# Four-layer graph network: three-part bf16 aggregation, segment maxima in two steps, and loads of four places at once

### What does this kernel compute?

```python
# layer 0: mean of the neighbours, dense, relu
agg = segment_sum(x[src], dst); cnt = segment_sum(ones, dst)
x = layernorm(x + relu((agg / max(cnt, 1)) @ W.T + b))
# layer 1: mean of the neighbours, two dense products, row norm, batch norm, relu
mean = segment_sum(x[src], dst) / max(deg, 1)
x = layernorm(x + relu(batchnorm(l2norm(mean @ W_l.T + b_l + x @ W_r.T))))
# layer 2: two attention layers with 8 heads of 32, then an MLP
e = sum(q[dst] * k[src], -1) / sqrt(32)
a = exp(e - segment_max(e, dst)[dst])
h = LN(segment_sum(v[src] * a / segment_sum(a, dst)[dst]) @ Wo + h)
# layer 3: dense, plus sums of z = x @ w1 over the edges in both directions
x = layernorm(x + x @ w0.T + b + pad(segment_sum(z[src2], dst2)))
```

### Which lines change?

- **Aggregation.** The rows gathered are x in three bf16 parts (high, middle, low) that lie in one row of 1,536 bytes; a pair takes three bf16 matmuls into one sum. Two sums in turn take the place of one, the second in the free part of the last count bank. The gathers read their indices from the table without a copy, and their loop is unrolled.
- **The parts** of x are made in `build_tables` and those of x1 in `dense0`, by ScalarE and GpSimd, and stored to DRAM.
- **Loads.** One instruction loads the places or bins of four pairs (two at a batch's edges) into registers.
- **Segment maxima.** Scores are turned once a batch to 64 rows (pair and head) of 128 edges. The maxima of each row's first and last segment are found, chained over the pairs on 8 partitions, and brought back as the start values of two scans on 64 partitions. Masks for this are made in `build_tables`.
- **Neighbour sums.** The columns of counts come by ordinary DMA, ScalarE converts them, TensorE transposes them, and VectorE adds them in seven pieces.

The core of the diff:

```diff
+            for n in range(5):
+                part = x_parts[:, n % 2, :, :].bitcast(BF16)
+                rest = x_rest[:, n % 2, :, :]
+                pool.wait_ge(high_ready, n + 1)
+                if n >= 2:
+                    pool.wait_ge(low_ready, n - 1)
+                pool.tensor_tensor(rest, x_rows(n), part[:, :, 2 * D:3 * D], ALU.subtract).then_inc(rest_ready, 1)
+                pool.wait_ge(middle_ready, n + 1)
+                pool.tensor_tensor(rest, rest, part[:, :, D:2 * D], ALU.subtract).then_inc(last_rest_ready, 1)
...
+                    act.copy(part[:, :, 2 * D:3 * D], x_rows(n)).then_inc(high_ready, 1)
...
+                    act.copy(part[:, :, D:2 * D], rest).then_inc(middle_ready, 1)
+                    act.wait_ge(last_rest_ready, o + 1)
+                    act.copy(part[:, :, 0:D], rest).then_inc(low_ready, 1)
...
+                dve.tensor_tensor_scan(to_last[:, ::-1], fresh[:, 1:P + 1][:, ::-1], fresh[:, 1:P + 1][:, ::-1], 0.0,
+                                       ALU.min, ALU.min)
+                done(dve.tensor_tensor_scan(to_first, fresh[:, 0:P], fresh[:, 0:P], 0.0, ALU.min, ALU.min))
...
+def places(nc, engine, table, k, count, top):
+    return nc.values_load_multi_w_load_instructions(table[0:1, bass.ds(k, count)], engines=[engine],
+                                                    min_val=0, max_val=top)[1]
...
+    FIRST = {0: 2, 2: 4, 6: 2}
...
-        part = t.ps[0][:, 0:cols]
+        def part(j):
+            return t.ps[0][:, 0:cols] if j % 2 == 0 else t.ps[1 + SHARED][:, P:P + cols]
...
-            def step(i, slot):
-                if not isinstance(i, int) or i >= SLOTS:
+            for i in range(NBATCH):
+                slot = i % SLOTS
+                if i >= SLOTS:
                     pool.wait_ge(part_done, (i - SLOTS + 1) * G)
-                pool.tensor_copy(t.index[:, slot, :], t.src_i[:, bass.ds(i * G, G)]).then_inc(index_copied, 1)
-                pool.wait_ge(index_copied, i + 1)
-                pool.sem_inc(index_taken, 1)
                 for j in range(G):
-                    pool.indirect_dma_start(t.rows[:, slot, j, 0:width], None, table,
-                                            bass.IndirectOffsetOnAxis(t.index[:, slot, j:j + 1], 0)
+                    k = i * G + j
+                    pool.indirect_dma_start(t.rows[:, slot, j, 0:3 * width // 2], None, table,
+                                            bass.IndirectOffsetOnAxis(t.src_i[:, k:k + 1], 0)
                                             ).then_inc(gathered[slot], 16)
-            over_batches(pool, step)
         @block.tensor
...
                         pe.wait_ge(onehot_ready, 2 * i + j // HG + 1)
-                    if in_loop(i) or k >= 1:
+                    two_back(pe, added, k)
+                    if j == G - 1:
+                        pe.wait_ge(merged, (i + 1) * len(ON_DVE))
+                    parts = t.rows[:, slot, j, :].bitcast(BF16)
+                    sums = part(j)
+                    pe.matmul(sums, onehot[:, j // HG, j % HG, :], parts[:, 2 * width:2 * width + cols],
+                              start=True, stop=False, skip_group_check=True)
+                    pe.matmul(sums[:, 0:width], onehot[:, j // HG, j % HG, :], parts[:, width:2 * width],
+                              start=False, stop=False, skip_group_check=True)
+                    pe.matmul(sums[:, 0:width], onehot[:, j // HG, j % HG, :], parts[:, 0:width],
+                              start=False, stop=True, skip_group_check=True).then_inc(part_done, 1)
+                    if j < 5:
+                        count(i, slot, j)
+                    if j == G - 2:
                         pe.wait_ge(added, k)
-                    pe.matmul(part, onehot[:, j // HG, j % HG, :], t.rows[:, slot, j, 0:cols],
-                              start=True, stop=True, skip_group_check=True).then_inc(part_done, 1)
-                    if j < NC:
-                        count(i, slot, j)
...
-                    if not isinstance(k, int) or k >= 1:
-                        at = place(k - 1)
-                        add(k - 1, at)
+                    if not isinstance(k, int) or k >= 2:
+                        if j in FIRST:
+                            at = places(nc, mybir.EngineType.DVE, t.acc_at, k - 2, FIRST[j], (NB - 1) * W)
+                            first = j
...
+                if started(b, 4):
+                    o = b - 4
+                    pool.wait_ge(high_ready, o + 1)
...
+                    pool.tensor_tensor(x1_rest[:, o % RING, :], t.x[:, o * D:(o + 1) * D], parts[:, o % RING, 2 * D:3 * D],
+                                       ALU.subtract).then_inc(rest_ready, 1)
+                if started(b, 5):
+                    o = b - 5
+                    pool.wait_ge(middle_ready, o + 1)
+                    pool.tensor_tensor(x1_rest[:, o % RING, :], x1_rest[:, o % RING, :], parts[:, o % RING, D:2 * D],
+                                       ALU.subtract).then_inc(last_rest_ready, 1)
+            for b in range(NB + 5):
+                step(b, b % 2)
...
+                if started(b, 6):
+                    o = b - 6
+                    act.wait_ge(last_rest_ready, o + 1)
+                    act.copy(parts[:, o % RING, 0:D], x1_rest[:, o % RING, :]).then_inc(low_ready, 1)
+                if started(b, 5):
+                    o = b - 5
+                    act.wait_ge(rest_ready, o + 1)
+                    act.copy(parts[:, o % RING, D:2 * D], x1_rest[:, o % RING, :]).then_inc(middle_ready, 1)
+                if started(b, 4):
+                    o = b - 4
+                    act.wait_ge(norm.normed, o + 1)
...
+                    act.copy(parts[:, o % RING, 2 * D:3 * D], t.x[:, o * D:(o + 1) * D]).then_inc(high_ready, 1)
...
+            def turn_scores(b, par):
+                pe.wait_ge(score_ready, (b + 1) * (G // 2))
+                if in_loop(b) or b >= 1:
+                    pe.wait_ge(seg_max_ready, b)
+                pe.sem_inc(waited, 1)
+                pe.transpose(score_rows, scores[:, par, :], t.ident[:, :]).then_inc(score_turned, 1)
+            def turn_ends(b):
+                pe.wait_ge(laid_out_ready, b + 1)
+                pe.sem_inc(waited, 1)
+                pe.matmul(end_rows, own_head[:, :], laid_out[:, :, :].rearrange("p j t -> p (j t)"),
+                          start=True, stop=True).then_inc(ends_turned, 1)
+            def turn_limits(b):
+                pe.wait_ge(full_ready, b + 1)
+                pe.matmul(limit_rows, head_own[:, :, :].rearrange("p j h -> p (j h)"), full_max[:, :],
+                          start=True, stop=True).then_inc(limits_turned, 1)
...
+                mm = pe.transpose(max_cols, seg_max, t.ident[0:GH, 0:GH])
...
+            def own(rows):
+                return own_pair[:, :].unsqueeze(2).to_broadcast([GH, G, 2])
+            def find_ends(b, par):
+                dve.wait_ge(fresh_loaded[par], (b - par) * 16 + 32)
+                dve.wait_ge(score_turned, b + 1)
+                dve.sem_inc(ends_waited, 1)
+                first, last = masks[:, par, P + 1:2 * P + 1], masks[:, par, 2 * P + 1:ROW]
+                dve.tensor_tensor_reduce(unused, score_rows, first, 1.0, -BIG, ALU.add, ALU.max, ends[:, 0:1]
+                                         ).then_inc(ends_found, 1)
+                dve.tensor_tensor_reduce(unused_2, score_rows, last, 1.0, -BIG, ALU.add, ALU.max, ends[:, 1:2]
+                                         ).then_inc(ends_found, 1)
+                dve.wait_ge(ends_found, 2 * (b + 1))
+                if in_loop(b) or b >= 1:
+                    dve.wait_ge(ends_turned, b)
+                dve.tensor_tensor(laid_out[:, :, :], own(2), ends[:, :].unsqueeze(1).to_broadcast([GH, G, 2]),
+                                  ALU.mult).then_inc(laid_out_ready, 1)
+            def chain(b, par):
+                dve.wait_ge(ends_turned, b + 1)
                 if in_loop(b) or b >= 1:
                     dve.wait_ge(max_turned, b)
...
+                    dve.wait_ge(chain_ready, b)
+                start = chain_max[:, 1 - par, 2 * G - 1:2 * G] if in_loop(b) or b >= 1 else -BIG
+                dve.tensor_tensor_scan(chain_max[:, par, :], links[:, par, 0:2 * G], end_rows, start,
+                                       ALU.add, ALU.max).then_inc(chain_ready, 1)
+                dve.wait_ge(chain_ready, b + 1)
+                if in_loop(b) or b >= 1:
+                    dve.wait_ge(limits_turned, b)
+                dve.tensor_tensor_scan(full_max[:, ::-1], links[:, par, 1:2 * G + 1][:, ::-1], chain_max[:, par, ::-1],
+                                       -BIG, ALU.add, ALU.max).then_inc(full_ready, 1)
             def scans(b, par):
...
+                dve.wait_ge(limits_turned, b + 1)
+                dve.tensor_tensor(picked[:, :, :], own(2), limit_rows.rearrange("p (j t) -> p j t", j=G),
+                                  ALU.mult).then_inc(picked_ready, 1)
```

(113 more changed lines are left out.)

231 lines of the change are left out of this document (131 added, 100 removed).

### What does the profiler show before the change?

One profiled execution on the slowest core, in us unless ns is written; L12 is line 12 of the kernel. 1 busy time (PEld: TensorE's weight loads), 2 busy tenths in 40 slices (PEclk: granted clock), 3 DMA queues, 4 the chain that ended last, 5 costly groups with the idle time before them and its releaser, 6 DMA issues. The chain is left out here.

```text
span 4216.3 us, 77285 instructions
## 1 busy us (share of the span) xinstructions
PE 3373.9 (80%) x15062; PEld 2137.3 (51%) x15063; DVE 3101.6 (74%) x6431; ACT 1710.1 (41%) x4220; POOL 1859.1 (44%) x1890
## 2 busy tenths in 40 slices
PE   3999998688888972887888878688888878769797
PEld 2555554344444451755555555465555545449744
DVE  4777776776666637299999999739999999862366
ACT  0677776366666632333333332133333333223201
POOL 1777775377666500255555553025555555300000
PEclk8999999899999996899889898698888898869999
DMA  1444444244444401355444443044444444300294
GB/s 50 154 152 155 158 157 141 72 154 150 143 143 143 138 26 39 113 140 136 128 134 132 126 137 89 18 130 135 132 129 131 131 132 129 87 25 18 58 286 106
DMA packets 244750, 501.57 MB, mean 119 GB/s; under 512 B 113793, under 2 KB 140630, under 8 KB 244502
## 3 DMA queue, kind: packets, MB, share of 16 engines
q0 software_dynamic: 106496, 330.67, 28.8%
q1 hardware_dynamic: 134496, 165.40, 11.6%
q10 hardware_dynamic: 3510, 3.20, 0.2%
HBM read 368.55 MB, written 110.11 MB: 114 GB/s over the span
## 5 line engine op out<-in xcount | busy, mean ns | idle before, releaser
L1322 POOL DMA_INDIRECT rows<-dram_kv,index x832 | 913.4, 1098 | 319.1 <-issue 234.4
L627 PE MATMUL bank<-src_onehot_a,dst_onehot_a 128*128 128x512 fp8e4 (+1 forms) x3640 | 840.8, 362 | 0.0
L1381 PE MATMUL bank<-rows,edge_node 128*128 128x264 f32 x1664 | 631.9, 467 | 129.0 <-DVE acc L1548 128.2
L639 PE MATMUL bank<-rows,onehot_a 128*128 128x257 f32 (+1 forms) x1664 | 542.6, 408 | 153.6 <-DVE acc L733 127.4
L733 DVE TENSOR_TENSOR acc<-bank,acc 128x257 f32 (+1 forms) x832 | 352.7, 424 | 424.5 <-PE bank L639 384.4
L1345 PE MATMUL bank<-queries,node_edge 128*128 x1664 | 613.1, 456 | 48.5 <-DVE s L1466 12.2
L603 POOL DMA_INDIRECT rows<-in_x,index x416 | 450.6, 1083 | 159.4 <-issue 116.2
L627 PEld LDWEIGHTS bank<-src_onehot_a,dst_onehot_a 128*128 128x128 bf16 x3640 | 348.2, 99 | 339.5 <-issue 21.2
L603 POOL DMA_INDIRECT rows<-dram_x,index x416 | 432.3, 1039 | 159.2 <-issue 116.5
L639 PEld LDWEIGHTS bank<-rows,onehot_a 128*128 128x128 f32 x1664 | 289.6, 193 | 342.7 <-DVE acc L733 242.6
L1345 PEld LDWEIGHTS bank<-queries,node_edge 128*128 128x128 f32 x1664 | 315.7, 218 | 242.9 <-issue 218.4
(11 more groups left out here) (254 smaller groups left out, 4591.2 us busy)
## 6 DMA issues: line engine op xcount, KB each, us to landing
dram_edge_counts<-row_counts SPq DMA_DIRECT2D x104, 800.0 KB
rows<-dram_edge_counts SPq DMA_DIRECT2D x25, 800.0 KB, 4.7
rows<-dram_kv,index POOLq DMA_INDIRECT x832
dram_kv<-kv_out SPq DMA_DIRECT2D x50, 260.0 KB, 2.0
rows<-in_x,index POOLq DMA_INDIRECT x416
rows<-dram_x,index POOLq DMA_INDIRECT x416
dram_x<-x SPq DMA_DIRECT2D x50, 128.0 KB, 1.7
fresh<-dram_segment_bias SPq DMA_DIRECT2D x104, 32.0 KB
```

The source lines that it names most:

```text
L627: mm = pe.matmul(counts(c), dst_onehot[:, ring, n, :], src_onehot[:, ring, n, :].bitcast(F8)[:, edges(c)], start=c in ON_DVE and n == 0, s ...
L639: pe.matmul(part, onehot[:, j // HG, j % HG, :], t.rows[:, slot, j, 0:cols], start=True, stop=True, skip_group_check=True).then_inc(part_d ...
L1322: pool.indirect_dma_start(t.rows[:, slot, j, :], None, d.kv, bass.IndirectOffsetOnAxis(t.index[:, slot, j:j + 1], 0)).then_inc(gathered[sl ...
L1381: pe.matmul(t.ps[3 + j % 2][:, 0:W], onehot[:, slot, j, :], t.rows[:, slot, j, 0:W], start=True, stop=True).then_inc(part_done, 1)
```

### How long did it take before?

| | |
|---|---|
| median of 3 runs | 4210.05 us (4208.7 to 4215.41) |
| profiled execution | 4218.31 us, span 4216.3 us |
| TensorE matmuls busy | 3373.9 us (80%) |
| VectorE busy | 3101.6 us (74%) |
| ScalarE busy | 1710.1 us (41%) |
| GpSimd busy | 1859.1 us (44%) |
| mean granted TensorE clock | 0.901 |
| moved by DMA | 501.57 MB, mean 119 GB/s |

### What was expected?

Stages run one after another and are summed; VectorE paces the attention layers, and GpSimd's gathers become the aggregations' limit. 4210 - 205 - 85 + 80 + 15 = 4015 us, between 3915 and 4105.

### Did it help?

Change in run time: +0.5%.

The changed kernel takes 4234.82 us (median of 5 runs, 4231.85 to 4238.24) against 4214.05 us in the same comparison: a ratio of 1.005, with a 95% interval of 1.0036 to 1.0065. It is slightly slower.

What follows compares the result with a forecast made beforehand.

Steps and rivals of the forecast that it cites:

- the scans' replacement: Attention layers: nine short operations, 2.8 us a batch, replace three scans of 4.8 us; -205 us over 104 batches.
- the loads of four pairs at a time: Attention layers: loading places or bins for four pairs at once adds little; no size given.
- The exchanges with TensorE: Rival, attention layers: exchanges eat the scans' whole gain, gathers hold the aggregations; about 4305 us; chance of slower 0.06.
- Neighbour sums: Neighbour-sum stage: transposing DMA goes, 625 transposes of 97 us come on top, some overlapped; +80 us.
- Aggregations: Two aggregations: the index copy's 42 us of waiting a stage disappears, the gathers' own time becomes the limit; -85 us.
- Tables and first dense stage: Tables and first dense stage: the bf16 split and the masks lengthen them a little; guessed +15 us.

### Why was the prediction wrong?

The prediction said 4015 us; the kernel took 4234.82 us, 0.5% more than before.

**The main cause: loads of four register values at a time stop VectorE, and to a lesser part TensorE, in the attention layers, and they ate what the shorter scans saved.** The prediction put the scans' replacement at 2.0 us less a batch, 205 us over 104 batches (208 by its own factors), and said that the loads of four pairs at a time add little. The first half was right: the maxima took 2.5 us of VectorE's time a batch in place of 4.8, 234 us less over both layers. The second half is the step that failed. At the two places in a batch where the loads stand VectorE now idled 213 us, nearly all of it marked issue, in place of 30 us, and before the product with the queries 107 us in place of 78. These two take 212 of the 234 us, and the two attention stretches together shortened by only 19 us. The kernel before with no change but the loads of four took 4406 us, 187 us more than without (one run). The changed kernel with no loads at all in the attention layers (every pair then uses bin 0, so the sums as such are left out) took 3962 us, 273 us less (one run); as the single loads of before are missing there too, this bounds the price of the loads and does not measure that of four against one.

**How a load costs.** One load of four places holds VectorE's queue for 1.4 us: 0.34 us for the load, then register work and a bound assertion for each place. Before, a load of one place took 0.6 us, and in the case read from the trace an operation of 0.67 us ran meanwhile and covered it. A quarter of the load instructions is thus not a quarter of the cost: the register work for each place stays, and it now comes in one piece that no operation there is long enough to cover; 0.92 us stayed open in the case read, behind an operation of 0.69 us. The kernel before showed this price in its queue rows, of which the prediction names none; a cost that is covered appears in no idle column.

The Trainium skill (page "DMA: Bandwidth & Descriptors", section "Latency and other measured facts") gives `tensor_load` a floor of about 600 ns, which the compiler amortizes by unrolling four times by default. The traces here do not bear the floor out for these loads from SBUF: the load itself took 0.31 us for one value and 0.34 us for four. Four at once did amortize the load itself, but not what follows it, the register work for each value.

**The saving itself opened a second gap.** With one load a pair again on both engines the kernel took only 0.9% less than the changed one (a ratio to the kernel before of 0.9961 in place of 1.005): 107 us of idle time moved to behind the new chains of short dependent operations, where a load follows an operation of 0.17 us (0.71 us idle in the median) or of 0.48 us (0.33 us). Moving those two loads of a batch ahead of the chains, behind an operation of 0.68 us, brought 0.9826. The long scans of before had been cover for loads, not only work: 98 of its loads ran under the scan of 2.28 us, with no idle time behind any of them. So loads of one would not have brought the forecast time either.

**The exchanges with TensorE,** which the prediction named as the strongest way to a slower kernel, were not the cause. They are all present in the run without loads that took 3962 us, and after the change VectorE waited for them only some 5 us before the operation that reads the limits.

**Neighbour sums: direction right, size too small.** The prediction took 97 us of transposes, some of it overlapped, as +80 us; measured +111 us. With the old form of this stage alone put back the kernel took 4121 us (one run), 114 us less than the changed one. Nothing was overlapped: TensorE's busy time in the stage rose by 100 us, from 140.5 to 240.7. The rest fits the timeline, in which the transposes of a piece and VectorE's add of 0.69 us that reads them share one bank and alternate: 1.50 us a piece, 9.9 us a block of seven pieces. The term left out this wait; no run gave the transposes a second bank, so its share is argued, not shown.

**Aggregations: mechanism right, the sum near it in part by luck.** The prediction took the 42 us that the gathers of each stage waited for the index copy, -85 us; measured -109 us (-27.5 and -81.2). The rows with 1.5 times the bytes did not hold the gathers: one took 1.047 us, against 1.04 to 1.08 before, while the DMA engines' share rose from 0.47 to 0.65 in the first aggregation. There the time from the first to the last gather fell by 44 us, from 618.9 to 574.8, as foreseen, but the last sum came 17 us later behind the last gather than before (33.8 us after it in place of 17.2). That the second gained more was not foreseen. Before, VectorE had 39.5 us of issue idle there against 0.2 in the first (one such place in the timelines of VectorE and of TensorE):

```profile
1236.21 0.42 DVE L733 TENSOR_TENSOR acc<-bank,acc 128x256 f32 x1 [3.40 <-issue]
1236.69 1.22 PE L639 MATMUL bank<-rows,onehot_a 128*128 128x256 f32 x2 [3.12 <-DVE acc L733]
```

Each of ten such idle times, of 3.4 to 4.1 us, stands behind the branch of VectorE's queue back to the head of its loop: its next instruction began 2.7 to 3.5 us after the branch, against 0.23 to 0.27 us in the first aggregation and in both after the change. TensorE idled 3.1 to 3.9 us each time, and its granted clock averaged 0.95 over the stage against 0.98 in the first; after, it was 0.99 in both. A round of four batches took 53 us against 48. So the change removed a cost that the prediction had not seen. Why the branch was slow in this one stage no run shows.

**Tables and first dense stage:** guessed +15 us, measured +22 and +9.5 us. Neither this nor the aggregations decide the outcome.

So the stages outside the attention layers, -109 + 111 + 32, make about +34 us, and the attention's 19 us and some small gains elsewhere leave it at +14 us in the traces. The range of 3915 to 4105 us was missed because the cost of the loads was set to nothing without a row for it.

### What carries over to other kernels?

A register load costs time on the engine's own queue, and whether that is seen depends on the length of the operation that runs ahead of it: here a load of one value left 0.71 us open behind an operation of 0.17 us and 0.05 us behind one of 0.69 us. Before making an operation shorter or batching loads, read the queue's rows (load, register work, assertions), and ask what covers them now and what will cover them afterwards. Several small loads behind long operations can be cheaper than one large load, and a load belongs ahead of a chain of short dependent operations, not behind it.

### What was not expected of the hardware?

- A load instruction of four values took 0.34 us in the queue against 0.31 us for one; most of the rest of its 1.4 us is register work for each value (0.18 us median for an operation).
- An indirect gather of 128 rows took 1.047 us at 1,536 bytes a row and 1.04 us at 1,024: its time on GpSimd did not follow the bytes.
- In the second aggregation before, VectorE's branch back to the head of its loop cost 2.7 to 3.5 us in each of ten rounds, and 0.23 to 0.27 us in the first aggregation, which the same function builds.
- In one of these rounds TensorE idled 3.12 us for VectorE ahead of 1236.7 us, and from 1236 to 1242 us its granted clock was 0.50, the lower of its two levels (1.2 GHz): five count matmuls took 2.34 us. From 1243 to 1249 us it was 1.00 (2.4 GHz), and five took 1.24 us. The clock fell so at each of the ten idle times; over the stage the mean was 0.95. In the changed kernel the same stage ran at 1.00 from 900 us on.
